# PE turns the masked y next to the second up product instead of next to the mixer product

## The chip, the core and the metric

The kernel runs on one core of one Trainium2 chip. The metric is the device time of one execution in microseconds (us), of which the median of several runs is given. The engines are TensorE (PE, matmuls; its weight loads are listed as PEld), VectorE (DVE), ScalarE (ACT), GpSimd (POOL) and SyncE (SP). Each has a queue of its own, worked off in order, and they wait for each other through semaphores.

## What is computed

The input x is 32 samples of 128 tokens by 2048 features, float32. Two residual layers follow each other:

```python
# layer 0: low-rank adapter of the sample, then a grouped feed-forward on permuted features
Bx = einsum('bni,bri->bnr', x, B[adapter_ids]);  c = einsum('bnr,bor->bno', Bx, A[adapter_ids])
t = c[:, perm] as (tokens, 16 heads, 128)
t = gelu(einsum('bhd,hdm->bhm', t, up));  t = einsum('bhm,hmd->bhd', t, down)   # M = 512
x = x + unpermute(t)
# layer 1: token mixer of the sample's session, then a dense layer with 6-bit weights
h = gelu(einsum('bct,bch->bht', x * cmask, W_sess[session]) + b_sess[session])  # HID = 256
y = (einsum('bht,hs->bst', h, W2) + b2) * tmask
x = x + einsum('bsk,nk->bsn', y, (unpacked - zero_point) * scale) + bias
```

## The kernel before, in words

Stage 0 makes the product of up and A for every head and adapter, splits it into three bf16 parts and stores it. Stage 1 holds the feed-forward of layer 0 and the mixer of layer 1. Stage 2 is the dense product of layer 1. The change is in stage 1.

Stage 1 has 128 steps, one for each pair of head and group of 4 samples (512 tokens). The `step_loop` unrolls 8 of them (k = 0 to 7), for i = 0 to 15. A step is a software pipeline: PE works on several items of different age in one step. In the steps of i = 0, 1 and 2 a `group` is given, and PE also makes the adapter product (`bx_chunk`, `bx_select`) of a later group. In the 13 x 8 = 104 steps from i = 3 on `group` is None, and that product is left out.

In such a step PE does, in this order: `hidden(i, k, 0)`, the first half of the up product of this step's item (L653, 8 short bf16 matmuls of 128 columns whose weights lie at an address taken from a register, since the adapter is chosen at run time); four transposes of x1 of the item two steps back (L742); `down_half(0)`, six matmuls of 512 columns (L674); `hidden(i, k, 1)` (L653 again), whose wait is on the mixer's gelu of the step before (L749); `down_half(1)`, six more (L674); `turn_y`, four transposes of the masked y of the item eight steps back (L688); in steps k = 2 and k = 6 `load_adapters`, which reads the adapter numbers of the next iteration into four registers (L644); `mixer_hidden`, six matmuls (L707); `mixer_out`, six matmuls (L723). The waits of `mixer_hidden` are at L696, L697 (only for the first sample of a group, so in steps k = 2 and k = 6) and L699.

ACT takes the up product through gelu twice (L870, L872), copies turned x1 (L928) and turned y (L892), does the mixer's gelu (L901) and adds b2 (L916), which ends last in a step. DVE then masks y (L1152; the semaphore is set when its accumulator is read), splits the mixer's and the feed-forward's activations into high and low parts (L1161, L1163, L1131) and adds x1 (L1197). `turn_y` waits for the mask of its item (s_ym, set by L1152 in the same step) and for the copy of the item before (s_ye, by ACT one step earlier), and writes the bank TY, which nothing else uses in these steps. POOL issues the gathers and scatters.

Of the kernel before, what the change touches and what calls it, by code (L numbers as in the profile page):

```python
# [56 lines left out]
def earlier(i, k, lag):  # L57

    i2, k2 = i + (k - lag) // UNROLL, (k - lag) % UNROLL
    if isinstance(i, int) and not 0 <= i2 < LAST:  # L60
        return None
    return i2, k2
# [29 lines left out]
def wait(engine, sem, count):  # L92

    if not (isinstance(count, int) and count <= 0):
        engine.wait_ge(sem, count)

def build(nc, xT, adown, bdown, up, down, w_sess, b_sess, w2, b2, qw, dense, perm, perm_row,
          adapter, session, chan_len, time_len, ident, expand, rows, out):
    with ExitStack() as top:  # L100
# [492 lines left out]
        def _(pe):  # L593
# [26 lines left out]
            def bx_select(g):  # L620

                pe.wait_ge(s_bxa, HQ * (g + 1))
                pe.wait_ge(s_sel, g + 1)
                if isinstance(g, int) and g < AHEAD:
                    wait(pe, s_bxe, g)
                for b in range(GB):
                    mm = nc.tensor.matmul(YP[:, b * C:(b + 1) * C], sel[:, b, :],
                                          bx_sb[:, b * C:(b + 1) * C], start=True, stop=True)
                mm.then_inc(s_bxs, 1)
# [12 lines left out]
            def load_adapters(it, par):  # L642
                for b in range(GB):
                    pe.reg_load(regs[par][b], adapters[:, bass.ds(it * GB + b, 1)])  # L644

            def hidden(i, k, part):

                u = U[(k + part) % 2]
                for m in range(2):
                    for b in range(GB):  # L650
                        col = (2 * part + m) * P
                        g_tile = gw[0:KG, k % HQ, bass.ds(chosen[b], 1), col:col + P].rearrange("p o m -> p (o m)")
                        mm = nc.tensor.matmul(u[:, m, b * C:(b + 1) * C], g_tile,  # L653
                                              bxw[0:KG, k // HQ, b * C:(b + 1) * C], start=True, stop=True)
                mm.then_inc(s_u, 1)

            def step(i, k, group):
                s = UNROLL * i + k
                now, dn, tx = earlier(i, k, 0), earlier(i, k, 1), earlier(i, k, 2)
                m1, m2, ty = earlier(i, k, 6), earlier(i, k, 7), earlier(i, k, 8)  # L660

                def down_half(half):

                    j = UNROLL * dn[0] + dn[1]
                    par, hq = dn[1] // HQ, dn[1] % HQ
                    if half == 0:
                        if par == 0:
                            pe.wait_ge(s_dld, dn[0] // (NG // 2) * HQ + (hq + 1))
                        pe.wait_ge(s_gs, 2 * j + 2)
                        if not tx:  # L670
                            wait(pe, s_x1, j)
                    for m in range(half * MT // 2, (half + 1) * MT // 2):
                        for n, (w, a) in enumerate(((0, ah), (1, ah), (0, al))):
                            mm = nc.tensor.matmul(DN, dwt[:, hq, w, m, :], a[:, dn[1] % 2, m // 2, m % 2, :],  # L674
                                                  start=(m == 0 and n == 0), stop=(m == MT - 1 and n == 2))
                    if half == 1:
                        mm.then_inc(s_dn, 1)

                def turn_y():

                    v = UNROLL * ty[0] + ty[1]
                    pe.wait_ge(s_ym, v + 1)
                    if group is None:
                        wait(pe, s_ye, v + CREDIT)
                    else:
                        pe.wait_ge(s_bxa, HQ * group + k % HQ + 1)
                    for t in range(HQ):
                        mm = nc.tensor.transpose(TY[:, t * P:(t + 1) * P], ym[:, t * P:(t + 1) * P], ident_sb[:])  # L688
                    mm.then_inc(s_ty, 1)

                def mixer_hidden():

                    v = UNROLL * m1[0] + m1[1]
                    par, b = m1[1] // GB, m1[1] % GB
                    if b == 0:
                        pe.wait_ge(s_wld[par], 16 * GB * (m1[0] + 1))  # L696
                        pe.wait_ge(s_xl, v + GB)  # L697
                    if now:
                        pe.wait_ge(s_gl, 2 * s + 1)  # L699
                    else:  # L700
                        pe.wait_ge(s_gl, 2 * STEPS)
                        pe.wait_ge(s_gl1, v - 1)
                    u = U[k % 2]
                    for x in range(2):
                        n = 0
                        for w, a in ((0, xch_), (1, xch_), (0, xcl_)):
                            mm = nc.tensor.matmul(u[:, x, :], ws[:, par, b, w, x * P:(x + 1) * P],  # L707
                                                  a[:, par, b, :], start=(n == 0), stop=(n == 2))
                            n += 1
                    mm.then_inc(s_m1, 1)  # L710

                def mixer_out():

                    v = UNROLL * m2[0] + m2[1]
                    pe.wait_ge(s_gs1, v + 1)
                    if not (ty and now):
                        wait(pe, s_yb, v)
                    if group is not None and k % HQ == HQ - 1:
                        pe.wait_ge(s_bxe, group + 1)
                    n = 0  # L720
                    for x in range(2):
                        for w, a in ((w2h, mh), (w2l, mh), (w2h, ml)):
                            mm = nc.tensor.matmul(YP, w[:, x, :], a[:, x, :],  # L723
                                                  start=(n == 0), stop=(n == 5))
                            n += 1
                    mm.then_inc(s_m2, 1)
# [17 lines left out]
                    mm.then_inc(s_tx, 1)  # L744
                if dn:
                    down_half(0)
                if now:
                    if earlier(i, k, 7):
                        pe.wait_ge(s_gl1, s - 6)  # L749
                    hidden(i, k, 1)  # L750
# [4 lines left out]
                if dn:  # L755
                    down_half(1)
                if now:
                    if ty:
                        turn_y()
                    if group is not None and k % HQ == HQ - 1:  # L760
                        bx_select(group)
                    if k % HQ == HQ // 2:
                        load_adapters(2 * i + (k // HQ + 1), 1 - k // HQ)
                    if m1:
                        mixer_hidden()
                    if m2:
                        mixer_out()
                else:
                    if m1:
                        mixer_hidden()  # L770
                    if m2:
                        mixer_out()
                    turn_y()

            pe.sem_inc(s_m2, CREDIT)
            load_adapters(0, 0)
            step_loop(pe, step, 8)
            pe.sem_inc(s_ph2, 1)
            pe.wait_ge(s_ph2, 4)
# [536 lines left out]
```

## Time and profile before

| what | before |
| --- | --- |
| median of 3 runs | 2162.89 us |
| lowest and highest run | 2160.75 and 2164.72 us |
| span of the profiled execution | 2162.3 us |
| mean granted clock of TensorE | 0.982 of full |
| PE busy in the span | 2057.1 us (95%) |
| DVE, ACT, POOL busy | 1234.3, 1146.8, 665.1 us |
| stretch of the 104 changed steps | 388.2 to 1161.1 us |
| PE busy in that stretch | 767.55 of 772.90 us |

The profiled execution's own time is its span, 2162.3 us, 0.6 below the median. A row of a timeline gives the start in us from the start of the span, the length, engine, source line, operation, what is written and read, and the count of merged instructions; a bracket at the end gives the idle time before it and what ended it. In a merged row of n equal matmuls, the starts lie (length - length of one) / (n - 1) apart. The recorded ends of matmuls are modelled and overlap the next one's start; only starts are compared here.

### The profile page before, as it was taken

How to read it: one execution, taken by the hardware profiler on the slowest of the kernel's cores; microseconds unless marked ns; L12 is line 12 of the kernel's file. 1: busy time of each engine (PE TensorE's matmuls, PEld its weight loads, DVE VectorE, ACT ScalarE, POOL GpSimd, SP SyncE). 2: the span in 40 equal slices, each digit the busy share in tenths (PEclk: the TensorE clock that was granted, in tenths of full speed). 3: DMA queues.
4: the chain of work that ended last, by engine and by line, in shares of the span. 5: the costliest groups of instructions: out<-in, count | busy, mean ns of one | idle time of the engine just before them, and what ended most of it. 6: DMA issues, size and time to landing. Idle time of an engine off the chain costs nothing. (4 is left out here: it accounts for less than half of the span.)

```text
span 2162.3 us, 35720 instructions
## 1 busy us (share of the span) xinstructions
PE 2057.1 (95%) x10608; PEld 1603.1 (74%) x10609; DVE 1234.3 (57%) x1750; ACT 1146.8 (53%) x1579; POOL 665.1 (31%) x684
## 2 busy tenths in 40 slices
PE   4679999999999999999999899999999999999997
PEld 1246666778877788878887578888888888888885
DVE  3546565888888888888887643333333333333333
ACT  0145555888888888888887642222222222222221
POOL 4015444465546555465553210000000000000001
PEclk8789999999999999999999999999999999999998
DMA  6965555565457455655544764444545555444444
GB/s 235 303 202 192 187 189 186 155 188 153 137 161 207 151 154 156 179 168 153 157 138 160 247 214 140 139 139 135 154 146 150 150 150 149 143 145 144 133 134 146
DMA packets 205423, 360.67 MB, mean 167 GB/s; under 512 B 21953, under 2 KB 99393, under 8 KB 200898
## 3 DMA queue, kind: packets, MB, share of 16 engines
q1 hardware_dynamic: 82720, 162.70, 26.5%
q0 software_dynamic: 44544, 152.87, 21.3%
q10 hardware_dynamic: 78114, 44.55, 6.8%
q8 instruction: 22, 0.36, 0.1%
q14 instruction: 23, 0.19, 0.0%
HBM read 249.93 MB, written 110.10 MB: 167 GB/s over the span
## 5 line engine op out<-in xcount | busy, mean ns | idle before, releaser
L801 PE MATMUL psum<-yh,q_sb 128*128 128x512 f32 x2048 | 799.2, 390 | 2.8 <-issue 2.0
L803 PE MATMUL psum<-yl,q_sb 128*128 128x512 f32 x2048 | 797.3, 389 | 0.0
L1225 DVE TENSOR_TENSOR yl<-yr,yh 128x512 fp32r<-128x512 f32 x256 | 176.0, 693 | 556.3 <-ACT yh L968 556.3
L968 ACT ACTIVATE yh<-yr 128x512 fp32r<-128x512 f32 x256 | 159.4, 629 | 612.9 <-PE psum L803 612.9
L801 PEld LDWEIGHTS psum<-yh,q_sb 128*128 128x128 f32 x2048 | 384.4, 188 | 91.2 <-DVE dense_t L1235 5.3
L803 PEld LDWEIGHTS psum<-yl,q_sb 128*128 128x128 f32 x2048 | 384.5, 188 | 78.7
L674 PE MATMUL psum<-act_h,dwt 128*128 128x512 f32 x1024 | 350.7, 423 | 2.6 <-DVE act_l L1131 2.3
L1131 DVE TENSOR_TENSOR act_l<-act_raw,act_h 128x1024 fp32r<-128x1024 f32 x256 | 318.7, 1245 | 29.4 <-ACT act_raw L872 29.4
L589 POOL DMA_DIRECT2D out<-dense_t x128 | 69.2, 540 | 836.0 <-DVE dense_t L1242 821.9
L870 ACT ACTIVATE act_h<-psum 128x1024 fp32r<-128x1024 f32 x256 | 265.3, 1036 | 21.0 <-PE psum L653 20.8
L872 ACT ACTIVATE act_raw<-psum 128x1024 f32<-128x1024 f32 x256 | 267.5, 1045 | 0.0
L490 POOL DMA_INDIRECT x_rows<-xt,step_x_idx x128 | 145.4, 1136 | 293.0 <-DVE xt L1197 268.8
L901 ACT ACTIVATE act_raw<-psum,bias_v 128x512 f32<-128x512 f32 x256 | 162.0, 686 | 112.7 <-PE psum L707 109.0
L1152 DVE SCALAR_TENSOR_TENSOR y_masked<-permrow_f,time_f,y_biased 128x512 f32<-128x512 f32 (+1 forms) x128 | 98.1, 766 | 207.0 <-ACT y_biased L916 207.0
L674 PEld LDWEIGHTS psum<-act_h,dwt 128*128 128x128 f32 x1024 | 175.1, 189 | 38.0 <-issue 11.0
L674 PE MATMUL psum<-act_l,dwt 128*128 128x512 f32 x512 | 201.8, 394 | 0.0
L707 PE MATMUL psum<-x1c_h,ws 128*128 128x512 f32 x512 | 170.5, 414 | 8.0 <-issue 8.0
L653 PEld LDWEIGHTS psum<-bxw,gw 112*128 x2048 | 117.0, 98 | 81.7 <-issue 80.7
L473 POOL DMA_INDIRECT xt<-xT,step_x_idx x128 | 158.4, 1238 | 58.4 <-issue 31.7
L482 POOL DMA_INDIRECT ws<-ws_parts,step_w_idx x128 | 157.1, 1227 | 59.5 <-issue 35.2
L653 PE MATMUL psum<-bxw,gw 112*128 112x128 bf16 x2048 | 161.3, 221 | 11.5 <-DMA bxw<-bx_parts 10.9
L1163 DVE TENSOR_TENSOR mixer_l<-act_raw,mixer_h 128x1024 fp32r<-128x1024 f32 x128 | 161.0, 1258 | 4.4
(95 smaller groups left out, 2370.8 us busy)
## 6 DMA issues: line engine op xcount, KB each, us to landing
yr<-y_rows SPq DMA_DIRECT2D x256, 256.0 KB, 3.4
xch<-xT SPq DMA_DIRECT2D x64, 512.0 KB, 4.5
x1r<-x_rows SPq DMA_DIRECT2D x128, 256.0 KB, 3.7
out<-dense_t POOLq DMA_DIRECT2D x128, 256.0 KB, 3.6
y_rows<-y_turned ACTq DMA_DIRECT2D x120, 256.0 KB
gw<-g_parts SPq DMA_DIRECT2D x48, 256.0 KB, 5.2
g_parts<-gpart ACTq DMA_DIRECT2D x24, 256.0 KB, 6.3
draw<-down SPq DMA_DIRECT2D x4, 1024.0 KB, 7.6
```

Of the source, the lines that this page charges most:

```text
L653: mm = nc.tensor.matmul(u[:, m, b * C:(b + 1) * C], g_tile, bxw[0:KG, k // HQ, b * C:(b + 1) * C], start=True, stop=True)
L674: mm = nc.tensor.matmul(DN, dwt[:, hq, w, m, :], a[:, dn[1] % 2, m // 2, m % 2, :], start=(m == 0 and n == 0), stop=(m == MT - 1 and n == 2))
L707: mm = nc.tensor.matmul(u[:, x, :], ws[:, par, b, w, x * P:(x + 1) * P], a[:, par, b, :], start=(n == 0), stop=(n == 2))
L801: nc.tensor.matmul(psum[:, n, :], q_sb[:, k, col:col + P], yh[:, k % 4, :], start=(k == 0), stop=False)
L803: mm = nc.tensor.matmul(psum[:, n, :], q_sb[:, k, col:col + P], yl[:, k % 4, :], start=False, stop=(k == NK - 1))
L870: nc.scalar.activation(ah[:, k % 2, part, :, :], U[(k + part) % 2], ACT.Gelu)
L872: nc.scalar.activation(raw[:, part, :, :], U[(k + part) % 2], ACT.Gelu).then_inc(s_gl, 1)
L901: a = nc.scalar.activation(raw[:, 2, x, :], U[k % 2][:, x, :], ACT.Gelu, bias=bias_v[:, x, bass.ds(b, 1)])
L968: nc.scalar.activation(yh[:, k % 4, :], yr[:, k % 4, :], ACT.Copy).then_inc(s_yh, 1)
L1131: v.tensor_tensor(al[:, par, slot, :, :], raw[:, slot, :, :], ah[:, par, slot, :, :].bitcast(F32), ALU.subtract).then_inc(done_sem, 1)
L1163: v.tensor_tensor(ml[:], raw[:, 2, :, :], mh[:].bitcast(F32), ALU.subtract).then_inc(s_gs1, 1)
L1225: v.tensor_tensor(yl[:, k % 4, :], yr[:, k % 4, :], yh[:, k % 4, :].bitcast(F32), ALU.subtract).then_inc(s_ysp, 1)
```

## The change

In the steps without the adapter product the four transposes of y are issued behind `down_half(0)` and ahead of `hidden(i, k, 1)`, instead of behind `down_half(1)`. In the steps with the adapter product, and in the last eight steps of the pipeline's tail, the place is as before.

```diff
                 if dn:
                     down_half(0)
+                if now and ty and group is None:
+                    turn_y()
                 if now:
                     if earlier(i, k, 7):
                         pe.wait_ge(s_gl1, s - 6)
                     hidden(i, k, 1)
@@
                 if dn:
                     down_half(1)
                 if now:
-                    if ty:
+                    if ty and group is not None:
                         turn_y()
                     if group is not None and k % HQ == HQ - 1:
                         bx_select(group)
```

## Rows read from the trace of the kernel before

**Rows 1.** The page: busy us (share of the span) and instructions of each engine.
```profile
PE 2057.1 (95%) x10608; PEld 1603.1 (74%) x10609; DVE 1234.3 (57%) x1750; ACT 1146.8 (53%) x1579; POOL 665.1 (31%) x684
```

**Rows 2.** Windows, the stretch of the changed steps: busy us (instructions), clock, DMA.
```profile
388.20:1161.10 772.90, 767.55 (x4945) 614.86 (x4944) 638.18 (x824) 678.54 (x928) 437.68 (x390) 1.00 0.55 164
```

**Rows 3.** Timeline of PE, one step: start us, us, engine, line, count.
```profile
1003.88 0.62 PE L653 MATMUL psum<-bxw,gw 112*128 112x128 bf16 x8
...
1005.95 0.40 PE L674 MATMUL psum<-act_l,dwt 128*128 128x512 f32 x1
1006.19 0.62 PE L653 MATMUL psum<-bxw,gw 112*128 112x128 bf16 x8
1006.62 0.71 PE L674 MATMUL psum<-act_h,dwt 128*128 128x512 f32 x2
...
1007.87 0.39 PE L674 MATMUL psum<-act_l,dwt 128*128 128x512 f32 x1
1008.10 0.60 PE L688 MATMUL psum<-ident_sb,y_masked 128*128 128x128 f32 x4
1008.45 0.70 PE L707 MATMUL psum<-x1c_h,ws 128*128 128x512 f32 x2
...
1011.28 0.23 PE L653 MATMUL psum<-bxw,gw 112*128 112x128 bf16 x1
```

**Rows 4.** Timeline of PE's weight loads (PEld) in the same step.
```profile
1006.18 0.45 PEld L653 LDWEIGHTS psum<-bxw,gw 112*128 x8 [0.28 <-issue]
...
1007.87 0.59 PEld L688 LDWEIGHTS psum<-ident_sb,y_masked 128*128 128x128 f32 x4
1008.42 0.30 PEld L707 LDWEIGHTS psum<-x1c_h,ws 128*128 128x128 f32 x2
```

**Rows 5.** Timeline of ACT (the step before) and DVE (the step shown).
```profile
1002.81 0.69 ACT L901 ACTIVATE act_raw<-psum,bias_v 128x512 f32<-128x512 f32 x1 [0.80 <-PE psum L707]
...
1005.61 0.08 DVE L1152 DVE_READ_ACCUMULATOR y_masked<-permrow_f,time_f,y_biased  x1
```

**Rows 6.** Source lines L644 and L699, same step: ns min/median/max, first and last start.
```profile
L644 PEldq FUSED_REGOPS  x4: 46/46/74, 1006.2 to 1007.6; - x4
L644 PEldq TENSOR_LOAD <-ad_v x4: 297/298/306, 1006.3 to 1007.7; - x4
...
L699 PEldq ALU_OP  x1: 36/36/36, 1008.3 to 1008.3; - x1
```

**Rows 7.** Timelines, and L699 by source, of two steps with a late mask.
```profile
390.28 0.40 PE L674 MATMUL psum<-act_l,dwt 128*128 128x512 f32 x1
...
390.99 0.08 DVE L1152 DVE_READ_ACCUMULATOR y_masked<-permrow_f,time_f,y_biased  x1
...
L699 PEldq ALU_OP  x1: 32/32/32, 391.1 to 391.1; - x1
...
608.50 0.40 PE L674 MATMUL psum<-act_l,dwt 128*128 128x512 f32 x1
...
608.74 0.86 PE L653 MATMUL psum<-bxw,gw 112*128 112x128 bf16 x8
...
609.10 0.75 DVE L1152 SCALAR_TENSOR_TENSOR y_masked<-permrow_f,time_f,y_biased 128x512 f32<-128x512 f32 x1 [2.93 <-ACT y_biased L916]
...
L699 PEldq ALU_OP  x1: 32/32/32, 609.9 to 609.9; - x1
...
615.29 0.73 PE L674 MATMUL psum<-act_h,dwt 128*128 128x512 f32 x2 [0.15 <-DVE act_l L1131]
```

**Rows 8.** Timeline of PE at 403 us and around 450 us.
```profile
407.29 0.60 PE L688 MATMUL psum<-ident_sb,y_masked 128*128 128x128 f32 x4
407.68 0.72 PE L707 MATMUL psum<-x1c_h,ws 128*128 128x512 f32 x2
...
449.95 1.11 PE L653 MATMUL psum<-bxw,gw 112*128 112x128 bf16 x8
...
457.60 0.66 PE L742 MATMUL psum<-ident_sb,xt 128*128 128x128 f32 x4 [1.32 <-DVE xt L1197]
```

## The prediction

> **What bounds the kernel now.** I read the page first: TensorE (PE) is busy 95% of the span [rows 1], and the windows put the 104 steps that the change touches at 388.2 to 1161.1 us, with PE busy 767.55 of 772.90 us at a clock of 1.00, the full 2.4 GHz [rows 2]. So the stage ends when PE's own stream ends, and a part of PE's sequence costs its time in full. Then I read one step on PE in order of time: the first up product starts at 1003.88 and the next step's at 1011.28, 7.40 us with no idle gap but what the short tiles cause [rows 3]. The other engines have room in that step: ScalarE (ACT) waits 0.80 us for the mixer product before L901 [rows 5]. Last I read PE's sequencer, the unit that hands PE its instructions and does register work itself (marked PEldq), because the adapter numbers and tile addresses are register work [rows 6].
>
> **The matmuls themselves.** Nothing is added or removed: four transposes (L688) and their weight loads move, in 104 steps, from behind down half 1 to behind down half 0. What changes is who is their neighbour.
> Before, from the last matmul of down half 0 to the second of down half 1 is 1005.95 to 1006.62+0.71-0.39=1006.94, 0.99 us; from the last of half 1 to the second mixer matmul is 1007.87 to 1008.45+0.70-0.39=1008.76, 0.89 us; together 1.88 [rows 3].
> After: long matmul to first transpose 0.23 (1007.87 to 1008.10); three transpose paces, (0.60-0.27)/3=0.11 each, so 0.33; T, from the last transpose to the first up matmul; up product and its follower 1006.19 to 1006.94, 0.75; long to long twice, 0.23 each. That is 1.77+T [rows 3].
> T is not in the trace. Low bound: the pace of the up product's own matmuls, (0.62-0.22)/7=0.06. High bound: a transpose run to its recorded end before the next starts, 0.27. The nearest row is the transposes' own pace, 0.11, since the up product's first load doesn't start under the running matmul: it starts at 1006.18, with its matmul at 1006.19, while the transposes' first load starts at 1007.87 with the previous matmul [rows 3, 4]. With T=0.11 the sum is 1.88, a change of 0.00, and a reading error of 0.01 is 1 us over 104 steps. With 0.06 it is 0.05 less, with 0.27 it is 0.16 more (16.6 us).
> The Trainium skill (TensorE: Matmul & The Clock Gate, Part 2) says that PE pulls a weight load ahead of matmuls in flight when it goes to the background buffer. By that rule T would be 0.06; for this load the row above disagrees.
>
> **The wait that moves.** The transposes' first load waits for the mask (L1152). In a plain step the mask ends at 1005.61+0.08=1005.69 [rows 5], and the new place of the first transpose is 1005.95+0.23=1006.18. The matmul is not late. But what is queued behind this wait? Two steps with a late mask tell. The sequencer's first register operation of the mixer product (L699, behind the transposes in program order) ran at 391.1, when the mask ended at 390.99+0.08=391.07, and at 609.9, when the mask ended at 609.10+0.75=609.85 [rows 7]. In the second the up product had started at 608.74 [rows 7]; in a plain step the sequencer reaches the first operation behind the transposes (L644 in the step shown) just when that product starts, 1006.2 against 1006.19 [rows 3, 6]. So a waiting load holds the sequencer until about 0.06 us after the mask. Six late masks in these steps all fit; two stand in the rows.
> The Trainium skill (Perfetto Trace Analysis, Tensor Engine Instruction) says the opposite: the instruction goes into a wait queue with its semaphore wait, and the sequencer is then ready for the next. The rows of this trace disagree with it.
>
> **What the held sequencer has left to do.** Before the change the up product's eight register operations are passed before this wait. After it they are behind it. Their rate shows where they are the limit: the eight matmuls took 1.11 us, (1.11-0.22)/7=0.127 apart, where 0.06 is usual [rows 8]. So: mask ends 1005.69, release 1005.75, 0.1 for the register work of one wait (two such waits lie between the last load of adapters and 1008.3), eight times 0.125 gives 1006.85. The eighth up matmul is handed over at about 1005.85+7x0.125=1006.73 and is wanted at 1007.04 (first transpose 1006.18+0.33+0.11, then seven paces of 0.06). That is in time, with 0.2 to 0.3 us of cover in plain steps. Down half 1 follows at once.
> In one step of four (k=2 and k=6) the sequencer next reads four adapter numbers (L644), 0.3 us each and one after the other, then passes three waits of the mixer product; only then can the mixer's first weight load go. That chain runs from 1006.2 (L644's first) to 1007.7+0.3, then to 1008.3 (L699), and by 1008.4 the load can go: 2.2 us [rows 6]. The load went at 1008.42 [rows 4], so today the chain just fits. The step at 403 us, where it ran a little longer, shows it binding: transposes to mixer 407.29 to 407.68, 0.39 instead of 0.35 [rows 8].
> After the change the chain starts at 1006.85 and the load goes at 1006.85+2.2=1009.05. Load to second mixer matmul is 1008.42 to 1008.76, 0.34 [rows 3, 4], so the second matmul is at 1009.39 where 1008.76 is due: 0.63 us lost. Over 26 steps that is 16.4 us. In five of the 26 steps PE is itself 0.3 to 0.8 us late behind VectorE (DVE), as at 615.29 [rows 7], so that part of the chain is covered; I take off 0.25 each, 1.3. Leaves 15.1 us. Nothing later gives it back: PE is the bound, and ACT and DVE only get more room.
>
> **Late masks.** Six of the 104 masks end after PE wants them. They run from the new wait: at 388 us, 391.07+0.06 against 390.28+0.23 (down half 0's last plus one pace; 0.62 us) [rows 7]; at 606 us, 609.91 against 608.50+0.23=608.73 (1.18), less 0.24 that the up product lost there before and 0.40 lost at 615.29 to DVE anyway, 0.54 [rows 3, 7, 8]; a third like it, 0.6. In these three the register work of the up product ends last: mask + 0.16 + 0.88 against mask + 0.06 + 0.44 + 0.42, another 0.12 each, 0.4. The other three come right before a step in which PE waits for DVE far longer, as at 457.60 (1.32 us idle) [rows 8], and cost nothing. Sum 0.62+0.54+0.6+0.4=2.2 us. If none were covered it would be about 7.
>
> **Small things at nothing.** The up product ends later by the transposes, 0.35 (1008.10 to 1008.45) [rows 3], so ACT's second gelu moves by at most that; ACT's idle 0.80 before L901 hides it and falls to 0.45 [rows 5]. The TY bank's copy (L892) keeps its place in ACT's queue. No DMA is issued at another point, and no queue but PE's changes.
>
> **Sum.** Profiled execution 2162.3 + 0.0 + 15.1 + 2.2 = 2179.6 us. The median of the runs is 0.6 above this execution: 2180.2, so I say 2180.
>
> **Rivals.**
> Sequencer not held (by the skill's rule above, or because L699 waited for something else that ended together with the mask): L644 starts at 1006.2 as now, the chain fits, and only the uncovered part of the late masks is left, 2162.9+1.8=2164.7: no change. For it: in plain steps the sequencer's times don't depend on the mask. Against: the late ones follow it within 0.1 us. It decides if the chain starts before about 1006.2; every 0.1 later costs 2.6 us.
> The up product's load is pulled under the last transpose (T=0.06): 0.05 in the 78 steps where the chain doesn't bind, -3.9, so 2176. Against: rows 4. By itself, with a free sequencer, 104 x 0.05=5.2 less: 2159.5, which is the only way to less time.
> The transposes drain before the next product (T=0.27): 0.16 in 78 steps, +12.5, so 2193. Against: long matmul to up product is 0.24, no drain [rows 3].
> Masks late in more steps: the cover in plain steps is 0.2 us (register work). If every mask came 0.3 later, 0.1 in 104 steps, +10, so 2190. The mask's time follows ACT's L916 and repeats to 0.02 in most steps.
>
> **How the numbers follow.** Forecast 0.80 (2180). Its own range: chain 2.1 to 2.2 (0.53 to 0.63 a step, 2.6 less), late masks 0 to 7, T's reading 1 either way: 2174 to 2186. Sequencer not held 0.10; load pulled ahead 0.04; drain or more late masks 0.06, most of it above 2187. To hold 8 in 10 I give 2171 to 2188, which leaves out the first rival. 0.2% of 2163 us is 4.3 us, about what this kernel's measurement can tell from no change. Slower: 0.80+0.03+0.06, 0.89. Same: 0.08. Faster: 0.03.
>
> **What the profile after would show.** The sequencer's L644 first at about 3.0 us after a step's start instead of 2.3; an idle of PE before L707 in every fourth step of some 0.3 to 0.4 us, released by nothing the profile names ("issue"); those steps 8.0 us long, the other three 7.40 or 7.41; ACT's wait before L901 at 0.45 in plain steps and longer in the fourth; windows: 388 to 1161 us longer by 17 us, the dense stage the same. The prediction is wrong if L644 keeps its 2.3 us, or if steps without L644 change their length by more than 0.05 us.

## The result and the profile after

The changed kernel takes 2181.02 us (median of 4 runs, 2178.92 to 2189.10) against 2161.9 us before (4 runs beside it, 2160.75 to 2164.72). The ratio is 1.009, with a 95% interval of 1.0067 to 1.0113: slower. The forecast was 2180.0 us. The profiled execution took 2181.20 us with a span of 2179.5 us; before its span was 2162.3.

The page of the changed kernel, busy us of each engine, to be held against [rows 1]:

```profile
PE 2064.5 (95%) x10608; PEld 1618.5 (74%) x10609; DVE 1233.7 (57%) x1750; ACT 1155.5 (53%) x1579; POOL 676.9 (31%) x684
```

Windows of the changed kernel, from the first changed step to the start of the dense stage, to be held against [rows 2]:

```profile
387.50:1178.40 790.90, 774.38 (x4945) 629.11 (x4944) 637.33 (x824) 687.07 (x928) 450.05 (x390) 1.00 0.54 160
```

The stretch is 790.90 us where it was 772.90: 18.0 us longer, at the same clock of 1.00. What follows it takes 1001.10 us here and took 1001.20 before. So the whole loss lies in the changed steps. PE's busy time there grew by 6.8 us only (774.38 against 767.55); the other 11 are idle time of PE. An engine that was busy nearly all the time has new holes.

The timeline of PE, two steps one after the other. The first (1016.99, k=2) is one that reads adapter numbers, the second (1024.99) a plain one; [rows 3] is the same for before:

```profile
1016.99 0.62 PE L653 MATMUL psum<-bxw,gw 112*128 112x128 bf16 x8
...
1019.07 0.39 PE L674 MATMUL psum<-act_l,dwt 128*128 128x512 f32 x1
1019.30 0.60 PE L688 MATMUL psum<-ident_sb,y_masked 128*128 128x128 f32 x4
1019.73 0.61 PE L653 MATMUL psum<-bxw,gw 112*128 112x128 bf16 x8
...
1021.40 0.39 PE L674 MATMUL psum<-act_l,dwt 128*128 128x512 f32 x1
1022.14 0.73 PE L707 MATMUL psum<-x1c_h,ws 128*128 128x512 f32 x2 [0.36 <-issue]
...
1024.99 0.62 PE L653 MATMUL psum<-bxw,gw 112*128 112x128 bf16 x8
...
1027.07 0.39 PE L674 MATMUL psum<-act_l,dwt 128*128 128x512 f32 x1
1027.30 0.60 PE L688 MATMUL psum<-ident_sb,y_masked 128*128 128x128 f32 x4
1027.73 0.61 PE L653 MATMUL psum<-bxw,gw 112*128 112x128 bf16 x8
1028.15 0.71 PE L674 MATMUL psum<-act_h,dwt 128*128 128x512 f32 x2
...
1029.40 0.39 PE L674 MATMUL psum<-act_l,dwt 128*128 128x512 f32 x1
1029.63 0.62 PE L707 MATMUL psum<-x1c_h,ws 128*128 128x512 f32 x2
...
1032.38 0.28 PE L653 MATMUL psum<-bxw,gw 112*128 112x128 bf16 x2
```

The first step lasts 1024.99-1016.99=8.00 us, the second 1032.38-1024.99=7.39; before, both kinds lasted 7.40 or 7.41. Up to the end of the second down half they are alike. Then the mixer product starts 0.23 us after the last matmul of half 1 in the plain step (1029.40 to 1029.63), and 0.74 us after it in the other (1021.40 to 1022.14), with the releaser "issue": no semaphore that the profile shows was outstanding.

PE's weight loads in the first of these steps, as in [rows 4]:

```profile
1019.07 0.59 PEld L688 LDWEIGHTS psum<-ident_sb,y_masked 128*128 128x128 f32 x4
1019.62 0.54 PEld L653 LDWEIGHTS psum<-bxw,gw 112*128 x8
...
1022.14 0.30 PEld L707 LDWEIGHTS psum<-x1c_h,ws 128*128 128x128 f32 x2 [0.78 <-issue]
```

The mixer's first load starts together with its matmul, after 0.78 us without any load. It was late itself, so the matmul had nothing to be covered by. Who hands the load over is PE's sequencer. Its register work in the same step, by source line, as in [rows 6]:

```profile
L644 PEldq FUSED_REGOPS  x4: 46/46/74, 1020.0 to 1021.4; - x4
L644 PEldq TENSOR_LOAD <-ad_v x4: 297/298/310, 1020.1 to 1021.5; - x4
...
L699 PEldq ALU_OP  x1: 36/36/36, 1022.0 to 1022.0; - x1
```

The four adapter loads begin at 1020.0, 3.0 us after the step's start, where they began 2.3 after it (1006.2 against 1003.88 in [rows 3, 6]). The last begins at 1021.5, L699 runs at 1022.0, and the matmul of 1022.14 follows.

ACT and DVE around this step, as in [rows 5]:

```profile
1015.93 0.69 ACT L903 ACTIVATE act_raw<-psum,bias_v 128x512 f32<-128x512 f32 x1 [0.52 <-PE psum L707]
...
1023.93 0.69 ACT L903 ACTIVATE act_raw<-psum,bias_v 128x512 f32<-128x512 f32 x1 [1.12 <-PE psum L707]
...
1018.73 0.08 DVE L1154 DVE_READ_ACCUMULATOR y_masked<-permrow_f,time_f,y_biased  x1
```

ACT's idle time before L903 (L901 before the change) is 0.52 us in the step at 1009.6 and 1.12 in the one at 1016.99, where it was 0.80. The mask ends at 1018.73+0.08=1018.81, 1.82 us after the step's start; before it was 1005.69-1003.88=1.81. The mask has not moved. What has moved is what stands behind the wait for it.

The waits of the changed stretch (us in all, times, longest):

```profile
PEld psum L707 <- issue: 18.9, 26, 0.9
ACT y_turned L894 <- DMA y_rows<-y_turned: 16.3, 8, 3.9
PEld psum L688 <- DVE y_masked L1154: 9.5, 8, 3.4
```

26 times the mixer's first load waits for its issue: all the steps with k=2 and k=6 in the stretch, and no other. 16.3 us of ACT's waits for the store of y, and 9.5 us of the transposes' waits for the mask, are the second, smaller matter, below.

From the start of the first changed step to that of the 104th, 103 steps on, it is 772.92 us before and 790.85 now, 17.9 more. That divides so: 0.02 less in each step, -2.1; the 13 steps with k=0 0.04 to 0.06 above the other plain ones, +0.8; the 26 with k=2 and k=6 at their usual 8.02 and 7.97, +15.8; what single steps of any kind take beyond their usual length, 10.0 before and 13.5 now, +3.5.

### The profile page after: what moved, and what is told of

Same layout as the page of the kernel before. It is cut to its first block and busy times, and to the rows that moved or that the text cites. A ratio compares the mean times of both kernels' runs of the same rounds, so it can differ in the third digit from the quotient of the medians.

```text
span 2179.5 us, 35720 instructions
## 1 busy us (share of the span) xinstructions
PE 2064.5 (95%) x10608; PEld 1618.5 (74%) x10609; DVE 1233.7 (57%) x1750; ACT 1155.5 (53%) x1579; POOL 676.9 (31%) x684
## 5 line engine op out<-in xcount | busy, mean ns | idle before, releaser
L874 ACT ACTIVATE act_raw<-psum 128x1024 f32<-128x1024 f32 x256 | 262.9, 1027 | 0.0
L490 POOL DMA_INDIRECT x_rows<-xt,step_x_idx x128 | 156.2, 1220 | 294.9 <-DVE xt L1199 271.1
L903 ACT ACTIVATE act_raw<-psum,bias_v 128x512 f32<-128x512 f32 x256 | 162.1, 685 | 99.6 <-PE psum L707 95.8
L707 PE MATMUL psum<-x1c_h,ws 128*128 128x512 f32 x512 | 164.0, 401 | 15.7 <-issue 15.7
L653 PE MATMUL psum<-bxw,gw 112*128 112x128 bf16 x2048 | 161.3, 221 | 13.6 <-DMA bxw<-bx_parts 13.6
L653 PEld LDWEIGHTS psum<-bxw,gw 112*128 x2048 | 126.6, 98 | 56.2 <-issue 53.6
```

The lines of the kernel that those rows point to most:

```text
L653: mm = nc.tensor.matmul(u[:, m, b * C:(b + 1) * C], g_tile, bxw[0:KG, k // HQ, b * C:(b + 1) * C], start=True, stop=True)
L874: nc.scalar.activation(raw[:, part, :, :], U[(k + part) % 2], ACT.Gelu).then_inc(s_gl, 1)
L903: a = nc.scalar.activation(raw[:, 2, x, :], U[k % 2][:, x, :], ACT.Gelu, bias=bias_v[:, x, bass.ds(b, 1)])
```

## The experiments

**The adapter loads behind the mixer product.** The changed kernel, but L644's four loads are issued after the mixer product's hidden part; the transposes stay in their new place.

```
                 if dn:
                     down_half(0)
+                if now and ty and group is None:
+                    turn_y()
...
-                    if ty:
+                    if ty and group is not None:
                         turn_y()
...
-                    if k % HQ == HQ // 2:
-                        load_adapters(2 * i + (k // HQ + 1), 1 - k // HQ)
                     if m1:
                         mixer_hidden()
+                    if k % HQ == HQ // 2:
+                        load_adapters(2 * i + (k // HQ + 1), 1 - k // HQ)
```

> The change, with the four loads of adapter numbers issued behind the mixer product instead of ahead of it. Held sequencer (my theory): the chain of register work no longer stands before the mixer's first weight load, so steps k=2 and k=6 get the plain length (7.39 us instead of 7.96 to 8.02); 26 x 0.6 less than the 2181.0 of the change, about 2165, and what is left over the kernel before is the late masks. Rival, the transposes' new neighbours (or a drain) cost the time: nothing moves, 2181. Rival, late masks cost the time: 2181.

Measured: 2166.08 us (12 runs, 2157.88 to 2173.25), 1.0017 of before (1.0001 to 1.0033), as expected. The steps with k=2 and k=6 now take 7.387 us, as the plain ones. PE's timeline in such a step, and then the adapter loads by source line in the same step, which started at 762.92:

```profile
767.32 0.39 PE L674 MATMUL psum<-act_l,dwt 128*128 128x512 f32 x1
767.55 0.62 PE L707 MATMUL psum<-x1c_h,ws 128*128 128x512 f32 x2
```

```profile
L644 PEldq TENSOR_LOAD <-ad_v x4: 297/298/312, 766.4 to 767.8; - x4
```

Half 1's last matmul to the mixer's first is 0.23 us again, and the loads run 3.5 us after the step's start, where they hold up nothing. 15 us of the 19 are gone with the transposes left where the change put them, and what settles it is the length of the 26 steps: the loss is not in the transposes themselves but in the adapter loads behind them. The total is not as clean as it looks. The swap has no condition on `group`, so it also holds ahead of the changed stretch: the four steps with k=2 or k=6 of i = 1 and 2 take 11.7 to 11.9 us, where they take 13.0 to 13.2 in the changed kernel, 5.1 us in all. The chain stands bare there in the kernel before and in the changed one alike, 2.5 us from the transposes to the mixer product where 0.36 is usual. The changed kernel in the step of 362.39:

```profile
372.54 0.72 PE L707 MATMUL psum<-x1c_h,ws 128*128 128x512 f32 x2 [1.90 <-issue]
```

Against that gain, the late steps of the stretch take 23.8 us beyond their usual length in this profiled execution, for 13.5 in that of the change; two of 16.0 and 13.4 us follow waits of ACT for the store of y of 7.5 and 4.4 us.

**The wait alone.** The kernel before, with nothing but the wait for the mask at the place where the change puts the transposes; the transposes stay behind down half 1.

```
                 if dn:
                     down_half(0)
+                if now and ty and group is None:
+                    pe.wait_ge(s_ym, UNROLL * ty[0] + ty[1] + 1)
```

> The kernel before, with the transposes in their old place and only the wait for the mask put ahead of the second up product. Held sequencer: all of the loss comes back without any matmul moved, and more, since the transposes no longer give the up product 0.44 us: its eight register operations end at 1.81+0.16+7x0.125+0.1=2.95 us of a step and the eighth matmul was at 2.71, so 0.24 in each of 104 steps (25 us), and in the 26 steps with adapter loads another 0.35 (9 us), with late masks about 2197. Rival, neighbours of the transposes: 2162 as before. Rival, late masks alone: 2162 plus some 5.

Measured: 2201.12 us (5 runs, 2197.23 to 2209.95), 1.0186 (1.0162 to 1.021). It moves no matmul, and it costs twice what the change does. Plain steps are at about 7.65 (+0.25), those with k=2 and k=6 at 8.10 (+0.69). PE in a step of the second kind:

```profile
1002.76 0.77 PE L653 MATMUL psum<-bxw,gw 112*128 112x128 bf16 x8
1003.34 0.71 PE L674 MATMUL psum<-act_h,dwt 128*128 128x512 f32 x2
...
1004.82 0.60 PE L688 MATMUL psum<-ident_sb,y_masked 128*128 128x128 f32 x4
1005.65 0.73 PE L707 MATMUL psum<-x1c_h,ws 128*128 128x512 f32 x2 [0.23 <-ACT act_raw L874]
```

Two places carry it. The up product to half 1 takes 0.58 us (1002.76 to 1003.34) where it took 0.43 in [rows 3]: the eight register operations, let go only after the mask, are slower than the matmuls that they feed. In the change the four transposes lie there and hide it. And transposes to mixer take 0.83 (1004.82 to 1005.65) instead of 0.35: the late chain. The run is 4 us above the expectation, and that is at the up product: it takes 0.67 us in the usual plain step and 0.87 in the steps with k=0, more than the 0.58 of this one. The k=0 steps have no more register work than the others (eight operations, 0.125 apart, in all of them); their mask ends 2.04 us after the step's start instead of 1.82, and the work starts 0.2 later. So the wait alone costs at just the two places where the prediction put register work behind it. This run shows what late register work costs, not what holds it: by the semaphore records of its trace, the wait for the mask is carried here by a register operation of the sequencer itself (L751 or L653), and in the kernel before and in the changed one by the weight load of the transposes (L688).

**The transposes early in all steps but those that load.** The change in k=0, 1, 3, 4, 5 and 7; k=2 and k=6 as before.

```
+                if now and ty and group is None and k % HQ != HQ // 2:
+                    turn_y()
...
-                    if ty:
+                    if ty and (group is not None or k % HQ == HQ // 2):
                         turn_y()
```

> The change in three of four steps only; in k=2 and k=6, where adapter numbers are loaded, the transposes stay behind down half 1. Held sequencer: the loss of those steps is gone, plain steps are 0.02 shorter as in the change (-1.6), late masks add 2 to 5: 2162 to 2166, the same as before. Rival, neighbours or drain: three quarters of the loss stays, 2176.

Measured: 2172.2 us (12 runs, 2160.56 to 2182.61), 1.0032 (1.0014 to 1.005). The step lengths came nearly as expected, 7.387 for the early ones (7.45 with k=0) and 7.407 for k=2 and k=6, and still the whole missed its range by about 6 us. At their usual lengths the 103 steps make 762.2 us, 0.7 less than before, so all that is lost is in late steps, 20.5 us in this execution. The profiled execution shows one step of 18.08 us. Its ACT, and PE behind it:

```profile
454.52 0.60 ACT L894 ACTIVATE y_turned<-psum 128x512 f32<-128x512 f32 x1 [9.15 <-DMA y_rows<-y_turned]
...
458.05 1.12 PE L688 MATMUL psum<-ident_sb,y_masked 128*128 128x128 f32 x4 [8.16 <-DVE y_masked L1154]
```

ACT waits 9.15 us for the store of the turned y to land before it may write that buffer again (L894). ACT's later work of the step, y_biased, comes after it, the mask after that, and PE's transposes stand 8.16 us. Before the change the second up product and down half 1 lay ahead of this wait; now they are behind it. The window of that idle stretch gives a granted clock of 0.68, and the one of the 7 us behind it is at 0.64: PE also works at a lower clock after the hole.

```profile
449.90:458.00 8.10, 0.00 (x0) 0.00 (x0) 0.76 (x3) 3.48 (x6) 3.62 (x4) 0.68 0.59 165
```

**One load more.** The kernel before with a fifth adapter load in each chain, into a register that nothing reads.

```
                         load_adapters(2 * i + (k // HQ + 1), 1 - k // HQ)
+                        if group is None:
+                            pe.reg_load(spare, adapters[:, bass.ds((2 * i + (k // HQ + 1)) * GB, 1)])
```

> The kernel before with one more register load (a fifth adapter number into a register that nothing reads) in steps k=2 and k=6 of the changed stretch. Held sequencer with a chain that just fits: the chain of register work grows from 2.2 by 0.46 us, the mixer's first weight load goes at 4.98 us of a step instead of 4.55, the second mixer matmul 0.43 later, in 26 steps: 11 us more than before. Rival, the chain has slack in the kernel before and the transposes' place made the loss: within 2 us of before.

Measured: 2163.52 us (10 runs), 0.999 (0.9977 to 1.0003). It tells nothing: the trace has 132 adapter loads, as before. The unused load isn't in the program that ran. What it gives is a repeat of the kernel before.

**A fifth load that is used.** The same, with the fifth number read again in the steps k=3 and k=7.

```
                 for b in range(GB):
                     pe.reg_load(regs[par][b], adapters[:, bass.ds(it * GB + b, 1)])
+                pe.reg_load(fifth[par], adapters[:, bass.ds(it * GB, 1)])
...
+                    if k % HQ == HQ - 1:
+                        chosen[0] = pe.snap(fifth[k // HQ], min_val=0, max_val=NA - 1)
```

> The kernel before with a fifth register load per group of adapter numbers, into a register that is used (the first sample's adapter number once more, taken for the steps k=3 and k=7), so that it stays in the program. Held sequencer with a chain that just fits: the chain grows from 2.2 by 0.46 us, the first weight load of the mixer goes at 4.98 us of a step instead of 4.55, 0.43 more in each of the 26 steps of the changed stretch: 7.84 us long, 11 us in all over the kernel before (about 2175). Rival, the chain has slack in the kernel before: steps of 7.41, within 2 us of before.

Measured: 2171.78 us (7 runs, 2167.31 to 2176.82) against 2163.54 of before, 1.0031 (1.0007 to 1.0054). The steps with k=2 and k=6 take 7.76, +0.36; the others stay at 7.407. PE in such a step (lines are two further on than in the kernel before), and the wait in the whole stretch:

```profile
771.93 0.60 PE L690 MATMUL psum<-ident_sb,y_masked 128*128 128x128 f32 x4
772.63 0.72 PE L709 MATMUL psum<-x1c_h,ws 128*128 128x512 f32 x2
```

```profile
PEld psum L709 <- issue: 7.7, 24, 0.4
```

Transposes to mixer take 0.70 us instead of 0.35. From the start of the fourth load to the mixer product it is 1.0 us, where it is 0.65 in the step at 403 us of the kernel before, in which the chain binds, and 0.72 in its usual step. So the fifth load lengthened the chain by a little under 0.4 and nearly all of it was lost: "the chain just fits" was right to within 0.1 us. The loss is a little under the 0.43 a step and 11 us expected.

**The transposes one place further on.** Directly behind the second up product, ahead of down half 1.

```
                     hidden(i, k, 1)
+                if now and ty and group is None:
+                    turn_y()
...
-                    if ty:
+                    if ty and group is not None:
                         turn_y()
```

> The transposes directly behind the second up product, ahead of down half 1. Then the wait for the mask is behind the up product's register work and ahead of the adapter loads, and the weight load of the first transpose can be pulled under the up product. Held sequencer: no hold before the up product, adapter chain starts at 2.33 us as before; the exposed weight load between the up product's short matmuls and down half 1 (0.32 instead of 0.23 to the second matmul, 0.06 of it beyond what the transposes expose) is saved: 0.055 x 104 = 5.7 less than before, at most 0.03 in 26 steps lost to the chain: about 2157. Rival, short tiles side by side bring nothing: 2162. Rival, any earlier wait for the mask costs as in the change: 2178.

Measured: 2161.35 us (11 runs, 2159.35 to 2163.47), 0.999 (0.9979 to 1.0001). A plain step:

```profile
1008.46 0.40 PE L674 MATMUL psum<-act_l,dwt 128*128 128x512 f32 x1
1008.70 0.62 PE L653 MATMUL psum<-bxw,gw 112*128 112x128 bf16 x8
1009.16 0.61 PE L688 MATMUL psum<-ident_sb,y_masked 128*128 128x128 f32 x4
1009.52 0.70 PE L674 MATMUL psum<-act_h,dwt 128*128 128x512 f32 x2
...
1010.76 0.39 PE L674 MATMUL psum<-act_l,dwt 128*128 128x512 f32 x1
1010.99 0.62 PE L707 MATMUL psum<-x1c_h,ws 128*128 128x512 f32 x2
```

Up product to transposes to half 1 is 0.46 and 0.36; the plain step is 7.353, 0.055 less than before, as expected: two products with short tiles side by side cost one change between short and long tiles less. The steps with k=2 and k=6 are at 7.37 to 7.40. That makes 77 x 0.055=4.2 and 26 x 0.02=0.5 us less; by the ratio some 2 of it are seen, and the run is 4 us above the 2157 expected. The profiled execution has two late steps of 9.7 and 10.4 us, with waits of ACT for the store of up to 4.8 us; its late steps take 11.6 us beyond the usual, for 10.0 before, which is 1.6 of the missing. No run with this order and two buffers alone was made, and the rest is within the interval.

**Two buffers for the turned y.** To take the store's wait away, y_turned gets a second buffer and a semaphore for each of the two; ACT then waits for the store of two steps ago. It was run with four orders of PE's work.

```
-        yt = sb(st1, "y_turned", [P, HQ, P], F32)
+        yt = sb(st1, "y_turned", [P, 2, HQ, P], F32)
...
-        s_yst = sem("y_stored")
+        s_yst = [sem(f"y_stored{n}") for n in range(2)]
...
-                        wait(act, s_yst, 16 * v + CREDIT)
+                        wait(act, y_sem, 16 * (UNROLL // 2 * ty[0] + ty[1] // 2) + CREDIT)
```

With the order of before:

> The kernel before with two buffers for the turned y: the control for the other two. PE lost 10 us over the plain steps there, partly behind store waits (15.1 us on ACT), partly behind VectorE while GpSimd splits down: 2 to 6 us less than before. Rival, the old place of the transposes hides the store waits fully: no change.

Measured: 2157.95 us (10 runs, 2156.6 to 2163.11), 0.9966 (0.9956 to 0.9977): 7 us less than the 2164.61 beside it, a little more than expected. All steps but the late ones 7.407. In the profiled executions the stretch gives 2.9 of it (770.00 us over the 103 steps for 772.92, late steps 7.1 for 10.0); the rest lies ahead of it, where the stretch starts at 384.58 instead of 388.21.

With the change as it is:

> The change with two buffers for the turned y on its way to HBM, so that ACT's copy of it no longer waits for the store of one step earlier (16.3 us of waits in the profile of the change, the longest 3.9). If the late masks come from these waits, through ACT's L903 and L918 to the mask and from there to PE's new wait, most late masks are gone: the steps at 937 us (12.14 us long) and 1160 us (9.97) become plain; 7 to 9 us less than the change, about 2172 to 2174, and the loss of steps k=2 and k=6 stays at 0.6 each. Rival, the late masks come from VectorE and GpSimd: no change, 2181.

Measured: 2174.32 us (7 runs, 2169.87 to 2176.17), 1.004 (1.0023 to 1.0057). No wait for the store is left; plain steps 7.387, k=2 8.07, k=6 7.91. Against the same buffers with the old order it is 16.4 us slower: the price of the change with the store's part taken out of both.

With the change and the adapter loads behind the mixer product:

> The change with both repairs, the adapter loads behind the mixer product and two buffers for the turned y, and the transposes in the changed place. If held sequencer and store waits are all that the changed place costs, this is as fast as the kernel before with two buffers (2158.0), less 0.02 a step: 2155 to 2159. If the changed place has another cost, it stays above 2160.

Measured: 2152.83 us (5 runs, 2151.43 to 2155.88), 0.9956 (0.9941 to 0.997), 2 us below its range. All but late steps are at 7.387 or, with k=0, 7.46. By the ratios it is 2 us better than the old order with two buffers (0.9956 against 0.9966), but the changed place is not what brings it. Over the 103 steps the profiled executions take 769.45 and 770.00 us, 0.6 apart, while the four steps ahead of the stretch are again 5 us shorter by the moved loads. With both of its costs removed the changed place is as good as the old one and no better. Against the 784.02 us of the run above, moving the loads alone takes 14.6 us out of the stretch: the cleanest measure of the chain, as no store is late in either.

With the transposes behind the up product, the loads behind the mixer product and two buffers:

> Transposes directly behind the second up product, adapter loads behind the mixer product, and two buffers for the turned y. Every step without a late wait 7.352 us, also k=2 and k=6 (7.387 with the loads in their old place); late masks of the store waits gone: 103 x 7.352 = 757 plus 4 to 6 for VectorE's late steps, 9 to 12 less than the kernel before, about 2152 to 2155.

Measured: 2147.34 us (4 runs, 2144.0 to 2149.24), 0.9908 (0.9885 to 0.9931), 5 us below its range. Steps of every kind take 7.353, but for the late ones. It is the fastest version, 17 us less than the 2164.61 of before beside it. Over the 103 steps it takes 764.99 us, 5.0 less than the old order with two buffers; another 5 come from the moved loads in the four steps ahead of the stretch, which the expectation had left out.

## Why the prediction was right

**The matmuls themselves** (predicted 0.00 a step) came out at -0.02, 7.387 against 7.407. Term by term, from the plain step at 1024.99: half 0 to transposes 0.23; three paces (0.60-0.27)/3=0.11, 0.33; T is 1027.73 less the start of the last transpose, 1027.30+0.60-0.27=1027.63, so 0.10; the up product to half 1 0.42 for 0.43. The value 0.11 for T was right, its reason was not. It was taken because the up product's load isn't pulled under the running matmul in [rows 4]. Here it is: the load starts at 1019.62, 0.11 ahead of its matmul at 1019.73, with the last transpose. T stays at 0.10 all the same, near the transposes' own pace of 0.11, so an early load alone doesn't shorten it. So what rival two says of the load came true, and its price of 0.06 did not. The Trainium skill (TensorE: Matmul & The Clock Gate, Part 2) has the load pulled ahead of matmuls in flight; the row behind a transpose agrees with it, 0.11 us ahead, and the one behind a 512-column matmul, 0.01 ahead in [rows 4], does not. The matmul ahead is not what decides: the transposes' own first load stands behind one of 512 columns too, and it starts 0.23 us ahead of its matmul (1007.87 to 1008.10). What decides is not shown.

**The held sequencer** is the step on which all hung, and it holds. The prediction had the first load of the chain at the mask's end and 0.06+0.1+1.0 us later: 1018.81+1.16=1019.97. It is at 1020.0. A step in which DVE is late tells the mask from the transposes as the thing waited for. DVE, the loads by source line, and PE in the k=2 step that starts at 709.09:

```profile
711.47 0.08 DVE L1154 DVE_READ_ACCUMULATOR y_masked<-permrow_f,time_f,y_biased  x1
...
L644 PEldq TENSOR_LOAD <-ad_v x4: 297/298/312, 712.8 to 714.2; - x4
...
712.44 0.60 PE L688 MATMUL psum<-ident_sb,y_masked 128*128 128x128 f32 x4
```

The mask ends at 711.55, 2.46 us after the step's start instead of 1.82, and the first load of a number (TENSOR_LOAD) starts at 712.8. In the step at 1016.99 it is 1020.1. Both are 1.3 us after the mask's end. To the transposes' start they stand at 0.4 and at 0.8. So what the loads follow is the mask, not the moment at which PE reaches the transposes. In all 26 steps the distance is the same: 1.29 us with k=2 and 1.22 with k=6, but for the first of each kind (1.36 and 1.33). The Trainium skill (Perfetto Trace Analysis, Tensor Engine Instruction) has the sequencer ready for the next instruction once the waiting one is in the wait queue; the rows of both kernels disagree with it for this load.

**The chain** (predicted 0.63 in 26 steps less 1.3, 15.1) measured 15.8 in the division above, where 16.4 was predicted before the discount, 0.6 in the usual such step: 8.02 or 7.97 against 7.39, with the mixer's first load at 1022.14-1016.99=5.15 after the step's start, where 1009.05-1003.88=5.17 was predicted. The discount of 1.3 for steps in which DVE is late shows where no store is late: with two buffers the usual lengths make 15.7, and moving the loads took 14.6 out of the stretch, 1.1 less. The prediction's reading for it is off in one of its five steps, the one at 704.68, which was late by 1.46 us and not by 0.3 to 0.8. The totals give back more, 15 us (2181.0 to 2166.1) or, with two buffers, 18 (by the ratios, 1.004 to 0.9956), but 5 of each lie ahead of the stretch; lengthening the chain by one load without the change costs 0.36 in these steps alone.

**The late masks** (predicted 2.2, with the discount 0.9 net) measured 3.5 in this execution. The prediction took the six masks as they stood and did not ask what had made them late. With two buffers, where no store is waited for, the late steps make 7.1 us in the old order and 6.6 in the new; so, as an estimate over different executions, 2.9 of the 10.0 and 6.9 of the 13.5 go with late stores, and DVE's part did not grow. The store's part did: it lands late, ACT's L894 waits for it, and PE stands at L688. The same wait stood behind four of the prediction's six, as in the kernel before at the step of 606.42, whose mask ended at 609.85:

```profile
606.60 0.60 ACT L892 ACTIVATE y_turned<-psum 128x512 f32<-128x512 f32 x1 [2.55 <-DMA y_rows<-y_turned]
```

The largest of the changed kernel: ACT, DVE and PE in the step at 936.99, which took 12.14 us:

```profile
938.84 0.60 ACT L894 ACTIVATE y_turned<-psum 128x512 f32<-128x512 f32 x1 [3.90 <-DMA y_rows<-y_turned]
...
942.26 0.08 DVE L1154 DVE_READ_ACCUMULATOR y_masked<-permrow_f,time_f,y_biased  x1
...
942.39 1.04 PE L688 MATMUL psum<-ident_sb,y_masked 128*128 128x128 f32 x4 [2.93 <-DVE y_masked L1154]
```

ACT waits 3.90 us for the store, the mask ends at 942.34, the transposes start at 942.39 after 2.93 us of idle time. The windows of this step's hole and of what follows it (clock is the number ahead of the DMA share):

```profile
936.90:942.30 5.40, 2.56 (x20) 1.85 (x18) 0.99 (x4) 3.46 (x6) 4.99 (x5) 1.00 1.04 206
942.30:947.40 5.10, 5.01 (x23) 4.30 (x24) 5.07 (x6) 3.12 (x4) 2.53 (x3) 0.67 0.69 220
```

Behind the hole PE is at a granted clock of 0.67: part of that stretch is at the lower of its two levels, 1.2 GHz, and the transposes take 1.04 us instead of 0.60. The old order had 1.9 us more of matmuls ahead of this wait. The store waits exist before too (15.1 us in 8 waits, against 16.3 in 8), and two buffers alone bring 7 us without any change of order. How late a store lands differs from execution to execution; where a single wait reached 9.15 us it cost more than all that was predicted here.

**Sum.** 2162.3-2.1+0.8+15.8+3.5-0.7-0.1=2179.5, where the last two are the earlier start of the stretch (387.57 for 388.21) and the rest of the kernel; the span is 2179.5. The prediction had 0.0, 15.1 and 2.2. The mechanism and the chain's size were right; that the sum came within 1 us is partly luck, since the late steps cost 2.6 more than predicted, and the terms left at nothing (-2.1, +0.8, -0.7, -0.1) with the chain's 0.6 less cancel that. The 0.8 is the last rival, masks late in more steps, in small: with k=0 the mask ends 0.2 us later than in the others, in the kernel before as well, and that uses up the predicted cover of 0.2 to 0.3 us for the up product's register work. DVE and PE in such a step, which started at 1002.14:

```profile
1004.09 0.08 DVE L1154 DVE_READ_ACCUMULATOR y_masked<-permrow_f,time_f,y_biased  x1
...
1004.88 0.66 PE L653 MATMUL psum<-bxw,gw 112*128 112x128 bf16 x8
1005.35 0.71 PE L674 MATMUL psum<-act_h,dwt 128*128 128x512 f32 x2
```

The mask ends at 1004.17, 2.03 after the step's start instead of 1.82. The up product takes 0.47 us to half 1 (1004.88 to 1005.35), where it is 0.42 in the others; the rest of the step is alike. In the steps with k=1 to 7 it shows no such stretch, so there the cover held.

What stays open: why the store of y lands late by 9 us in one execution and by 4 in another. The traces say where it does: the windows of the eight waits in the changed kernel, from 5 us ahead of each, have the DMA engines busy at 0.65 to 1.05, where the whole stretch has 0.54. That other transfers keep the store is likely from this, and no run tests it.

## What to carry to other kernels

Before you move an instruction that waits, list what its engine's sequencer has to do behind it (register loads, address arithmetic, the waits themselves) and not only the matmuls: here the matmul came in time, and a chain of 2.2 us of register work behind it had no cover. A wait belongs behind such a chain, or the chain behind the product that it does not feed; and a buffer whose store can land some us late wants a second one before work is put behind it. A product with small tiles was cheapest next to another one, by 0.055 us a step here; the best version, 2147 us, took that move, the moved loads and the second buffer together. And read what a repair gives step by step: a third of what the moved loads gave back lay in steps that the change had never touched.

## What the runs showed of the hardware

- A waiting weight load held PE's sequencer until its semaphore came: the first adapter load ran 1.29 us (k=2) or 1.22 us (k=6) after the mask's end, whether the transposes started 0.5 or 0.9 us after it.
- Four adapter loads of 0.3 us ran one after the other, their starts 0.46 us apart; a fifth that is used made the step 0.36 us longer.
- The register operations of the up product's eight addresses ran 0.125 us apart once the mask had let them go, where its matmuls run 0.06 apart.
- The up product's first load started 0.11 us ahead of its matmul behind a 128-column transpose, and 0.01 us ahead behind a 512-column matmul; the transposes' first load started 0.23 us ahead behind such a one [rows 3, 4].
- After 2.9 us without a matmul PE was granted 0.67 over the next 5.1 us, and after 8.2 us 0.64 over the next 7.
- ACT waited up to 9.15 us for a store of y to land, in a stretch where the usual step shows no such wait.
